# Self-attention schedule: turning, copying and weighing of probabilities one step later, with the first k piece and the last chunk's outputs

### What is the reference?

```python
x = x + attn(_layernorm(x), Wq, bq, Wk, bk, Wv, bv, rel_emb)          # the part that is changed
x = x + cross_attn(ctx, ctx, _layernorm(x), fm_w, fm_b, fc_w, fc_b)
x = x + experts(_layernorm(x), controller, f1, bias, f2)

def attn(x, Wq, bq, Wk, bk, Wv, bv, rel_emb):     # x (16, 512, 512), 16 heads of 32
    q, k, v = heads(x @ Wq + bq), heads(x @ Wk + bk), heads(x @ Wv + bv)
    scores = einsum('bhid,bhjd->bhij', q, k) / sqrt(32)
    bias = rel_emb[:, pos[:, None] - pos[None, :] + (L - 1)]
    a = softmax(scores + bias[None], axis=-1)
    return einsum('bhij,bhjd->bhid', a, v)        # heads put side by side
```

### What was edited?

Turning lags its step by 6 instead of 5, and copying by 8 instead of 7, which also exchanges the parity: copies of odd stripes, on ScalarE, now fall on odd steps. The k pieces go from places 1, 2, 3, 5 to 2, 3, 4, 5, the weighing from 8 to 11 to 9 to 12, where its last piece shares a step with the first q piece and is put ahead of it. Behind the last chunk the outputs, statistics and normalisation come one step later.

```diff
-    AHEAD, TURN_LAG, TAKE_LAG = 2, 5, 7
+    AHEAD, TURN_LAG, TAKE_LAG = 2, 6, 8
...
-    K_AT, WEIGH_AT, Q_AT = (1, 2, 3, 5), (8, 9, 10, 11), (12, 13, 14, 15)
+    K_AT, WEIGH_AT, Q_AT = (2, 3, 4, 5), (9, 10, 11, 12), (12, 13, 14, 15)
...
-    STATS_AT, NORM_AT, TURN_AT, QUERIES_AT = (17, 32), (18, 33), 28, 30
-    LAST_OUTPUTS_AT = (13, 29)
+    STATS_AT, NORM_AT, TURN_AT, QUERIES_AT = (18, 33), (19, 34), 28, 30
+    LAST_OUTPUTS_AT = (14, 30)
@@ pieces(n)
         if 1 < cc < CHUNKS and r == 0:
             yield ("o", cc - 2), range(T)
+        if r in WEIGH_AT and 0 < cc <= CHUNKS:
+            j = WEIGH_AT.index(r)
+            yield ("w", cc - 1), range(j, j + 1)
         if n - LAST in CONTEXT_AT:
...
         if r in K_AT and 0 < cc < CHUNKS - 1:
             k = K_AT.index(r)
             yield ("k", cc + 1), range(k, k + 1)
-        if r in WEIGH_AT and 0 < cc <= CHUNKS:
-            j = WEIGH_AT.index(r)
-            yield ("w", cc - 1), range(j, j + 1)
```

### What does the profiler show before the change?

One profiled execution on the slowest core, in us unless ns is written; L12 is line 12 of the kernel. 1 busy time (PEld: TensorE's weight loads), 2 busy tenths in 40 slices (PEclk: granted clock), 3 DMA queues, 4 the chain that ended last, 5 costly groups with the idle time before them and its releaser, 6 DMA issues. The chain is left out here.

```text
span 474.0 us, 9477 instructions; the slowest of 8 cores (463.1 to 474.0 us)
## 1 busy us (share of the span) xinstructions
PE 431.2 (91%) x3342; PEld 313.1 (66%) x3342; DVE 293.0 (62%) x632; ACT 294.1 (62%) x810; POOL 101.0 (21%) x116
## 2 busy tenths in 40 slices
PE   7789999989999899999785799999999899999875
PEld 5567885748574757596433567777777556998633
DVE  4685577677767777778648525566763746001494
ACT  2426468687869686888567755666674165333573
POOL 3321100121012101010225422444542321000026
PEclk9899999999999999999997989999999998888877
DMA  7877704864485447580001900600000098603404
GB/s 204 250 178 184 165 0 101 188 173 98 110 191 156 100 101 195 121 257 4 0 5 46 281 8 1 178 2 0 2 2 1 3 294 258 177 1 92 135 25 156
DMA packets 33117, 52.66 MB, mean 111 GB/s; under 512 B 5311, under 2 KB 12607, under 8 KB 33071
## 3 DMA queue, kind: packets, MB, share of 16 engines
q1 hardware_dynamic: 33071, 52.06, 41.8%
HBM read 33.17 MB, written 2.10 MB: 74 GB/s over the span
## 5 line engine op out<-in xcount | busy, mean ns | idle before, releaser
L657 ACT ACTIVATE sa_prob<-sa_prob,sa_top 128x512 f32<-128x512 f32 x128 | 92.1, 721 | 43.1 <-DVE sa_top L559 41.8
L559 DVE CUSTOM_DVE_ANT_0 sa_prob<-sa_ps_s,sa_bias 128x512 f32<-128x512 f32 x128 | 85.6, 686 | 22.5 <-PE sa_ps_s L362 12.4
L372 PEld LDWEIGHTS sa_ps_t<-shared_ident,sa_prob 128*128 128x128 f32 x512 | 59.9, 140 | 37.4 <-ACT sa_prob L657 26.7
L372 PE MATMUL sa_ps_t<-shared_ident,sa_prob 128*128 128x128 f32 x512 | 77.8, 276 | 2.6 <-ACT shared_y L495 2.5
L362 PE MATMUL sa_ps_s<-sa_stack 128*128 128x512 f32 x128 | 60.6, 476 | 2.3 <-DVE sa_top L559 1.7
L1014 PE MATMUL ca_ps_f<-ca_fc_split,ca_oT 128*128 128x512 f32 x192 | 54.1, 419 | 1.2 <-DVE tokens L1141 1.2
L495 DVE COPY shared_y<-sa_ps_t 128x512 f32<-128x512 f32 x62 | 42.7, 689 | 18.1 <-PE sa_ps_t L372 17.8
L1207 ACT ACTIVATE ca_prob<-ca_ps_s,ca_ntop 128x120 f32<-128x120 f32 x128 | 44.7, 367 | 4.8 <-DVE ca_ntop L1113 4.5
L904 POOL TENSOR_TENSOR ca_prob<-ca_prob,ca_rtotal 128x480 f32<-128x480 f32 x32 | 33.6, 1049 | 62.8 <-DVE ca_rtotal L1119 62.8
L332 PE MATMUL sa_ps_m<-early_xT_high,sa_w_parts 128*128 128x512 f32 x128 | 41.0, 402 | 3.3 <-DVE sa_split L532 3.0
L295 POOL TENSOR_TENSOR tokens<-tokens,sa_o 128x512 f32<-128x512 f32 x8 | 10.3, 1283 | 150.5 <-DVEq L576 150.5
(11 more groups left out here) (162 smaller groups left out, 773.9 us busy)
## 6 DMA issues: line engine op xcount, KB each, us to landing
sa_stack<-sa_split SPq DMA_DIRECT2D x128, 128.0 KB, 2.4
shared_y<-in_f SPq DMA_DIRECT2D x32, 256.0 KB, 6.4
sa_bias<-in_skewed SPq DMA_DIRECT2D x16, 448.0 KB, 7.9
late_f<-in_f SPq DMA_DIRECT2D x24, 256.0 KB, 5.1
cross_fc<-in_fc SPq DMA_DIRECT2D x1, 2048.0 KB, 10.1
late_f_last<-in_f SPq DMA_DIRECT2D x8, 256.0 KB, 5.5
out<-tokens SPq DMA_DIRECT2D x16, 128.0 KB, 1.8
tokens<-in_x SPq DMA_DIRECT2D x4, 256.0 KB, 3.3
```

The source lines that it names most:

```text
L372: tr = nc.tensor.transpose(ps_t[m % 3][:, t * P:(t + 1) * P], prob[:, h % PROBS, t, j * P:(j + 1) * P], ident[:])
L559: nc.vector.tensor_tensor_reduce(prob[:, hh % PROBS, t, :], ps_s[n % 3][:], bias[:, h % BIASES, off:off + L], -1.0, -LOWEST, ALU.add, ALU.min,
L657: nc.scalar.activation(tile, tile, ACT.Exp, bias=top[:, n % (2 * T):n % (2 * T) + 1], scale=-1.0, accum_out=total[:, cc, t, a:a + 1]).then ...
```

### How fast was the old version?

| | before |
|---|---|
| median of 3 runs, us | 473.87 (472.85 to 512.78) |
| the profiled execution, us | 475.76 |
| its span on the slowest core, us | 474.0 (cores 463.1 to 474.0) |
| PE busy | 431.2 us, 91% |
| DVE busy | 293.0 us, 62% |
| ACT busy | 294.1 us, 62% |
| POOL busy | 101.0 us, 21% |

### What happened to the run time?

New time over old: 1.0055, so slower.

The changed kernel took 475.74 us (median of 20 runs, 473.52 at the least), the kernel before 472.85 us (median of 20 beside it). The ratio is 1.0055, 95% interval 1.0038 to 1.0073: about 2.6 us slower, inside the forecast range, but slower where 0.4 us of gain was forecast.

The account below looks back on a forecast made before the run. The prediction took TensorE to bound the stretch, closely followed by ScalarE and VectorE. Its terms, 473.9 - 4 + 3.5 + 0.5, gave about 474 us; it forecast 473.5 us, between 468.5 and 479.

Parts of the forecast that it names:

- A large weight-load wait for the exponential is not lost time: Weight loads for the exponential: 24.2 us of waits pass while matmuls are busy; turning later gains nothing there.
- The move of the k piece wins 3.0 us of bank wait, up to 4 us with the rest: First k piece, place 1 to 2: 3.0 us bank wait removed; with copy wait and parity up to 4 us.
- The three bare places lose 0.5 us in each of seven chunks, 3.5 us; that work is made up at place 12: Places 6, 7, 8: TensorE runs into the copies, losing some 0.5 us a chunk, 3.5 us; work made up at 12.
- The parity helps: Steps taking k or q: ScalarE's share no longer stands behind a copy; part of the up to 4 us gain.
- The drain holds one more copy, 0.5 us: Behind the last chunk: the drain holds one more copy, costing about 0.5 us.
- The strongest way to the other side, a double step that starves ScalarE: Three bare steps cost TensorE 1.2 us a chunk, double step starves ScalarE 0.5 us; 484 us; slower by over 2%: 6%.

Follow-up runs that it names:

- the kernel with the filler: The changed kernel plus ten useless matmuls at place 8 of chunks 1 to 7; ratio to the kernel before 1.0045 (0.9961 to 1.0129).

### Why was the prediction wrong?

**The main cause.** The kernel became about 2.6 us slower because a quarter of the weighing left a place at which TensorE's time was free and went to one at which it is not. At place 8 of a chunk TensorE waits in any case: ScalarE and VectorE have just had to take the k (0.69 and 0.75 us beside their exponential, bias and copy), and the next scores' bank waits for that bias. With the weighing piece in it the step took 1.95 us; with the weighing moved alone it still took 1.95 us, 1.03 of it idle, while the step at place 12, now a weighing and a q piece, went from 1.36 to 2.57 us. That edit alone cost 3.8 us over the chunks and a ratio of 1.0089 (1.0044 to 1.0134). And the other way round: 1.27 us of useless matmuls put into place 8 of the changed kernel left the step at 1.88 us against 1.87 in chunks 2 to 6.

**"A large weight-load wait for the exponential is not lost time": right.** It stood at 24.2 us before and at 19.9 us after, without a gain, and at 17.5 us with the weighing moved alone, which was slower still: where a weighing piece runs, the loads of the next transposes wait 0.84 us behind it each time while the matmuls are busy. The page "Perfetto Trace Analysis" of the Trainium skill, section "Identifying the Most-Contended Engine", says that matmul busy time is no good measure of how near TensorE is to its limit. This case agrees: the stretch of the kernel before in which TensorE was busy 24.66 of 25 us held a step of 1.95 us, and that step took just as long when 1.06 us of matrix work was taken out of it.

**"The move of the k piece wins 3.0 us of bank wait, up to 4 us with the rest": the step that failed on the side of the gain.** The wait vanished from place 1, and with the k pieces moved alone places 1 to 5 took 7.59 us a chunk against 7.62: nothing was won. In the waits of that kernel's slowest core the entry for the shared bank fell from 3.0 to 1.1 us, and those for a copy and for the bias grew from 1.9 to 2.4 and from 1.7 to 1.9; the rest came back in longer steps that no entry names. In these steps VectorE takes the q, scales an output and adds the bias one behind the other, and TensorE's banks come free by that work; this reason is read from the timeline and not tested by a run of its own. The prediction took a wait's entry for its worth.

**"The three bare places lose 0.5 us in each of seven chunks, 3.5 us; that work is made up at place 12": the step of the cost that failed.** It looked for new idle time at place 8. The trace does show 0.79 us there, yet the step as a whole did not get longer (1.95 before, 1.87 after). The price was 1.2 us at place 12, for which the prediction had no term of its own. Over chunks 2 to 6 of the full change, place 12 gave +1.2 us a chunk, places 6 to 8 gave back 0.4 and places 1 to 5 0.6; chunk 1, which has no output to scale, lost 0.9 and the last one 0.4. What places 1 to 5 gave back is not the k piece's: with the weighing and outputs moved alone they gave 0.75. Together chunks 1 to 7 grew by 2.2 us (157.15 to 159.35), where -4 and +3.5 had been forecast. That the two misses nearly cancel, a gain of 4 us that did not come and a cost that came elsewhere, is luck, and it is why the time lay inside the range.

**"The parity helps": not shown.** With k and weighing moved, the new lags made chunks 1 to 7 1.8 us shorter, almost all of it in a single chunk whose length varied by 2.8 us between cores. What they won at places 6 to 8 (3.84 to 3.35 us) they lost elsewhere. They shortened the first chunk by 0.5 us (34.14 to 33.66, wherever the clock was full); by the program that chunk holds one turning less, which falls behind the last scores instead.

**"The drain holds one more copy, 0.5 us": right in size.** From the last scores to the last turning it took 6.1 us instead of 5.5. It is the sum of two things: the outputs' later place, with the lags of before, made it 5.0 us, and the new lags added 1.1 us to that.

**The strongest way to the other side, a double step that starves ScalarE: not seen.** The double step took 2.57 us, which is what its parts add up to (0.67 bare, 1.15 for a weighing piece, 0.69 for a q piece, 2.51), and the steps behind it stayed at 1.36 us.

**The sum.** The prediction's terms add up to 473.9 us, no change; the 0.4 us of gain in its forecast of 473.5 us stands in none of them. Measured by stages: first chunk -0.5, chunks 1 to 7 +2.2, drain +0.6, together +2.3 us; the timed runs gave 2.6 us, with an interval of 1.8 to 3.5 us. The stages are from one execution each. In chunks 2 and 4 VectorE waits for a bias's transfer, differently on every core (0 to 2.1 us in the kernel before), and chunk 4 was 1.2 us shorter after than before while all others were longer. In the five chunks without such waits (1, 3, 5, 6 and 7) the full change cost 2.9 us (108.4 to 111.3), and the weighing and outputs alone 3.5. So the loss is clear of that noise, but part of the agreement of 2.3 with 2.6 can be chance. In the profiled execution of the kernel after, the first chunk took 1.35 us longer than in three other kernels with the same instructions in it, for the clock given below; whether the timed runs had that is open.

### What carries over to other kernels?

Before a piece of work is moved in a schedule that several engines share, measure both steps it touches from one start to the next, not by busy time: a step that another engine sets carries extra work for nothing, up to the idle time in it, and a step that this engine sets charges its full length. A wait removed at one step is worth only what the next steps don't ask for again, so add up the steps behind it too. A lag can't be changed by itself: with turning and copying moved alone the weighing and the last copy waited behind them, and the kernel took 1.7% longer.

### What did the runs show of the hardware?

The granted clock differed between executions of the same instructions. In the first chunk TensorE is busy without a break; there the granted clock of the kernel after was 0.81 on all eight cores, on cores 0 to 3 from about 41 to 56 us and on cores 4 to 7 from about 42 to 50 us, and the kernel with the filler, which has the same program up to that point, had 1.00. The same stretches of both (us, busy and count of each engine, clock, DMA share, GB/s), first the kernel after:

```profile
45.00:50.00 5.00, 5.00 (x22) 4.19 (x22) 2.28 (x5) 1.55 (x4) 1.29 (x1) 0.81 0.92 194
50.00:55.00 5.00, 5.00 (x24) 4.21 (x24) 1.98 (x6) 2.75 (x6) 1.28 (x1) 0.81 1.05 228
```

then the kernel with the filler:

```profile
45.00:50.00 5.00, 5.00 (x27) 4.06 (x26) 2.59 (x6) 1.76 (x4) 1.30 (x1) 1.00 0.96 223
50.00:55.00 5.00, 5.00 (x27) 4.15 (x26) 3.22 (x7) 2.78 (x7) 1.29 (x1) 1.00 1.02 233
```

A step of 2.77 us took 3.15 us at 0.81. The granted clock of 0.81 is neither of the levels 1.2 and 2.4 GHz. The page "TensorE: Matmul & The Clock Gate" of the Trainium skill, Part 1, tells of a peak-current limit that holds a whole die at 13/16 of the clock while its cores run dense matmuls. In the first chunk of the kernel after, the four cores of a die rose from 0.81 within some 2 us of each other, which agrees with it; that seven of eight kernels ran the same dense stretch at 1.00 shows that it does not always come. The last part of the span does not agree with a whole die: from 400 to 440 us of the kernel before, cores 4 and 5 had 0.81 and cores 6 and 7 of the same die 1.00, at about the same busy time. Core 5, then core 6:

```profile
400.00:440.00 40.00, 39.12 (x380) 35.72 (x381) 3.81 (x6) 14.36 (x37) 0.00 (x0) 0.81 0.31 92
...
400.00:440.00 40.00, 37.72 (x551) 33.95 (x557) 4.64 (x8) 16.98 (x43) 0.00 (x0) 1.00 0.38 122
```

The lower level, 0.50 (1.2 GHz), came in the kernel with the last k piece at place 8 when TensorE had stood still. On its slowest core it waited 5.29 us at about 118 to 123 us, and the mean granted clock of three stretches was 1.00, 0.72 and 0.60:

```profile
115.00:120.00 5.00, 3.11 (x22) 2.48 (x20) 1.14 (x3) 0.51 (x2) 0.00 (x0) 1.00 0.61 136
120.00:125.00 5.00, 1.59 (x4) 1.20 (x5) 2.15 (x5) 2.52 (x6) 0.00 (x0) 0.72 0.24 54
125.00:130.00 5.00, 5.00 (x22) 4.21 (x20) 3.98 (x11) 3.38 (x11) 1.28 (x1) 0.60 0.00 0
```

So such a wait costs more than its own length: behind it, four transposes of a stripe took 1.05 us where they had taken 0.60 ahead of it.
